# Turning the own probabilities ahead of the older unit's values in a software-pipelined attention

## The diff under test

In the round's list of TensorE and in that of ScalarE, the step flip of unit r-3 now stands ahead of the step values of unit r-4. Nothing else is changed: the tail behind the last round, and the lists of VectorE, GpSimd and the queues, stay as they are.

```diff
@@ layer2_attention_tensor
             pair(r)
         if r >= 5:
             output(r - 5)
+        if 0 <= r - 3 < UNITS:
+            flip(r - 3)
         if 0 <= r - 4 < UNITS:
             values(r - 4)
-        if 0 <= r - 3 < UNITS:
-            flip(r - 3)
         if 0 <= r - 2 < UNITS:
             attend(r - 2)
         if 0 <= r - 1 < UNITS:
```

## The computation

```python
def _gqa(q, k, v):
    scale = 1.0 / np.sqrt(q.shape[-1])
    scores = jnp.einsum('bsghd,btgd->bghst', q, k) * scale
    p = jax.nn.softmax(scores, axis=-1)
    return jnp.einsum('bghst,btgd->bsghd', p, v)
...
core = _gqa(q, k, v).reshape(b, s, nh * d)        # q, k: projected from rounded x, then layer norm
...
xout = _gqa(qx, kx, vx).reshape(b, s, nh * d)     # kx, vx from the context
cat = jnp.concatenate([core, xout], axis=-1)
catq = _div_clamp_fp8(cat, proj_smooth)           # rounds to fp8
return jnp.einsum('bsi,oi->bso', catq, wproj) * (proj_in_scale * proj_w_scale)
```

## The kernel as it stood

| | before |
|---|---|
| median of 3 runs | 1061.99 us |
| profiled execution | 1066.27 us, span 1064.9 us |
| TensorE busy | 954.1 us (90%) |
| VectorE busy | 739.8 us (69%) |
| ScalarE busy | 656.4 us (62%) |
| GpSimd busy | 502.4 us (47%) |
| mean granted TensorE clock | 0.95 |

### Profiler output for the unedited kernel

The page is one execution under the profiler, slowest core; times in us unless marked ns, Lnnn a source line. Parts: engine busy times, 40 slices in busy tenths (PEclk is TensorE's granted clock), DMA queues, the critical chain, the costliest instruction groups (busy, mean ns, idle before and its releaser), DMA issues.

```text
span 1064.9 us, 17881 instructions
## 1 busy us (share of the span) xinstructions
PE 954.1 (90%) x5718; PEld 788.5 (74%) x5718; DVE 739.8 (69%) x1986; ACT 656.4 (62%) x1837; POOL 502.4 (47%) x553
## 2 busy tenths in 40 slices
PE   6989966889987987689999999999999989998997
PEld 5766644457875746668898889888888768687885
DVE  6564223777563467869998989898988598677344
ACT  2655531343343567759898989999988563653353
POOL 1417872366553553325444545455433155544463
PEclk9889998879989999879999999999999999998999
DMA  9506986500048662020202020202000081006774
GB/s 381 184 20 195 221 209 183 184 2 1 1 154 306 224 208 99 1 65 1 66 1 66 1 66 1 66 1 66 19 18 1 1 257 28 1 2 223 252 266 166
DMA packets 60333, 111.93 MB, mean 105 GB/s; under 512 B 13744, under 2 KB 38160, under 8 KB 58704
## 3 DMA queue, kind: packets, MB, share of 16 engines
q1 hardware_dynamic: 51328, 93.09, 26.2%
q0 software_dynamic: 8912, 17.70, 6.2%
HBM read 81.29 MB, written 29.22 MB: 104 GB/s over the span
## 4 chain that ended last, share of the span: by engine, by line
PE 50%; DVE 19%; ACT 13%; DMA 7%; issue 6%; POOL 4%; SPq 1%; DVEq 0%; ACTq 0%; POOLq 0%
PE bank L203 25%; PE bank L212 9%; DMA sum<-f_ys,f_index 3%; PE bank L2920 3%; ACT a_p L3324 3%; ACT a_p L3282 2%; ACT a_p L3332 2%; ACT a_qt L3307 2%; PE bank L1965 2%; PE bank L2970 2%; DVE stats L242 2%; PE bank L1459 1%; PE bank L2930 1%; PE bank L1453 1%; DVE a_top L3129 1%
## 5 line engine op out<-in xcount | busy, mean ns | idle before, releaser
L3436 POOL TENSOR_TENSOR a_p<-a_p,a_tot 128x128 f32<-128x128 f32 x64 | 50.7, 810 | 204.6 <-DVE a_tot L3077 204.6
L203 PE MATMUL bank<-a_w_high,a_in 128*128 128x256 f32 x384 | 99.4, 296 | 12.6 <-DVE a_in L2355 8.2
L203 PE MATMUL bank<-a_w_low,a_in 128*128 128x256 f32 x384 | 96.0, 287 | 0.0
L203 PEld LDWEIGHTS bank<-a_w_high,a_in 128*128 128x128 f32 x384 | 75.4, 196 | 14.1 <-issue 7.9
L212 PE MATMUL bank<-const 128*128 128x128 f32 x398 | 56.7, 301 | 23.7 <-DVE x L1188 10.4
L203 PEld LDWEIGHTS bank<-a_w_low,a_in 128*128 128x128 f32 x384 | 75.5, 197 | 0.0
L3324 ACT ACTIVATE a_p<-bank,a_top 128x256 f32<-128x256 f32 x128 | 59.3, 484 | 22.7 <-DVE a_top L3129 20.2
L212 PEld LDWEIGHTS bank<-const 128*128 128x128 f32 x398 | 51.5, 157 | 28.4 <-DVE x L1188 10.7
L203 PE MATMUL bank<-a_proj_high,a_catq 128*128 128x256 f32 x256 | 66.4, 296 | 4.6 <-DVE a_catq L2355 4.4
L3129 DVE TENSOR_REDUCE a_top<-bank 128x2 f32<-128x512 f32 (+1 forms) x96 | 57.2, 601 | 18.8 <-PE bank L2920 14.7
L203 PE MATMUL bank<-cols,a_kv 128*128 128x256 f32 x256 | 65.1, 399 | 4.5 <-ACT a_kv L3268 4.5
(11 more groups left out here) (456 smaller groups left out, 2953.7 us busy)
## 6 DMA issues: line engine op xcount, KB each, us to landing
experts<-in_experts SPq DMA_DIRECT2D x49, 384.0 KB, 4.6
f_expert<-in_experts SPq DMA_DIRECT2D x31, 384.0 KB, 5.6
third_shelf<-in_groups SPq DMA_DIRECT2D x8, 768.0 KB, 5.9
f_got<-f_xs SPq DMA_DIRECT2D x10, 516.0 KB, 8.4
third_shelf<-in_groups SPq DMA_DIRECT2D x8, 512.0 KB, 3.6
f_got<-f_ys SPq DMA_DIRECT2D x8, 512.0 KB, 5.2
f_xs<-blank_zero SPq DMA_DIRECT2D x1, 3999.0 KB, 21.6
l_expert<-in_experts SPq DMA_DIRECT2D x10, 384.0 KB, 7.6
```

What stands on the lines that cost most here:

```text
L203: ins = pe.matmul(out, lhs, rhs, start=start and n == 0, stop=stop and n == len(pairs) - 1, skip_group_check=shared)
L3436: g_.tensor_tensor(cross_probs(m, ti), cross_probs(m, ti), over(m.tot[n % 2][:, first:first + HPG], SC), ALU.mult).then_inc(*s["cross_weig ...
```

## Timing with the edit

The kernel now needs 3.7% more time.

The change made the kernel slower: 1097.74 us, the median of 4 runs (1096.43 to 1100.89), against 1061.1 us before in the same comparison. The ratio is 1.0369 with a 95% interval of 1.0329 to 1.0409.

The account below looks back on a forecast made before the run. TensorE was taken to bound the third attention; after the change, a loop through other engines makes rounds 13.81 us against 12.63. 26 x 1.18 = 31 us, plus possible longer stands and clock loss, gave 1093 us, range 1079 to 1106.

Parts of the forecast that it names:

- The stand: Second half of the turns on TensorE, waiting for ScalarE's query write out of bank 3: some 1.2 us a round.
- The other way that the prediction named: Query write runs ahead in most rounds, only the a_kv wait goes: about 1058 us; faster 0.05, within half a per cent 0.05.
- the wait for keys and values: Values on TensorE wait for a_kv of ScalarE, 3.5 us in 13 waits over 350 us; first-half turns can cover it.
- The step of the prediction: Third attention: 1.18 us more per round, in 26 of the 28 rounds that have both steps, 31 us.
- the loop: Query write, second turns, values, scores, rounding, statistics, query write through several engines: 13.81 us a round against 12.63.
- the idle gaps may cost some clock: TensorE's idle time might lower its granted clock; with some longer stands, a reason for 1093 us, no size of its own.

## Looking back

### Why the prediction was right, and what in its sum was luck

The prediction was slower, 1093 us in a range of 1079 to 1106; the kernel took 1097.74 us against 1061.1.

**The main cause is one PSUM bank, not the order of the steps.** The prediction said that the second half of the turns, put ahead of the values, would meet ScalarE's write of the normalised queries, which still reads bank 3. That is what happened: TensorE waited for that write 28 times, 40.3 us in all, a wait that the kernel before does not have. It is shown from two sides. With the whole changed order kept and only the bank of the second half changed to one that was free (with the waits that belong to it), the kernel took 1051.31 us. With the bank kept and only the second half put back behind the values, it took 1050.43 us. Both are faster than the kernel before (1059.23 us in that comparison). With TensorE's list exchanged alone the loss stayed (1108.01 us); with ScalarE's alone it was gone (1062.13 us, 0.4% over before).

**The stand is not given back, because it closes a loop.** The prediction added up query write, second turns, values, scores, rounding, statistics and query write again to 13.81 us a round. The round that it had read in the kernel before lasted 13.86 us in the kernel after, the mean of 23 rounds was 13.87, and the chain of waits runs through just these pieces. TensorE's matmuls behind the waiting turns did not pass it: the values started at 607.02, right behind turns that started at 606.45 after a wait of 1.49 us. The Trainium skill says so in "PSUM — Partial Sum Buffer", section "Engine vs sequencer instructions": matmuls start and complete in the order of the program. The trace agrees by those numbers.

The other way that the prediction named, that the query write runs ahead of the turns and only the wait for keys and values goes (about 1058 us), did not come: in that round the first half of the turns started at 604.23 and the query write at 604.80.

**The balance.** Of the 40.3 us of the new wait, 4.4 are the part of the wait for keys and values that the first half of the turns now covers (7.3 to 2.9 us). Another 3.9 stand in place of a wait for VectorE's copy of the cross probabilities, in the three rounds in which VectorE also makes the ternary weights; with the changed order and a free bank that wait is back (4.2 us), so it is the stand that hid it, not the order. That leaves 32.0. From the first query write to the last addition of an output the two traces differ by 481.7 - 449.2 = 32.5 us (399.6 to 881.3 after, 407.0 to 856.2 before).

**The size, and the luck in it.** The step of the prediction was 1.18 us more a round, 26 times, 31 us. It had one round, 12.63 us before, and its growth forecast was nearly that of this round: 1.23 us. That this one round could stand for all was luck. Over 23 rounds, from VectorE's addition of the output of unit 4 to that of unit 27, the mean was 12.60 us before and 13.87 after, 1.27 more; but single rounds went from 0.5 us shorter to 1.8 longer. In a quiet group of four the rounds were 12.69, 12.11, 11.58 and 12.62 us and grew by 1.74, 1.76, 1.77 and 1.26; 26 rounds like their mean would be some 42 us. Two rounds in which VectorE had held TensorE up took 14.04 and 14.80 us before and 14.04 and 14.28 after, so they lost nothing.

Two terms were off without harm. The stand was priced at some 1.2 us and measured 1.44 on the mean, but it did not enter the sum, which went by the loop. And 29 rounds have both steps (4 to 32), not 28; the stand came in 28 of them, also in the first (1.01 us), which had been left out, and not in the second, where TensorE had itself just waited 3.58 us for the first rounded output.

The forecast step is thus 31 us, that of the traces over the third attention 32.5, and that of the medians 36.6 us (35 to 43 by the interval of the ratio). The last two can't be set against each other: the profiled execution before the change took 1066.27 us, 5 us over the median and more than any other execution of that kernel, and the one after it 1096.43, the fastest of its four. Outside the third attention, where nothing was changed, the traces differ too: the first query write came at 397.6 to 407.0 us in the six kernels traced. Where the remaining 4 us of the medians lie is open.

**Two smaller points.** That the idle gaps may cost some clock was wrong: in the kernel after the granted clock was 1.00 in each 60 us window from 500 to 860, with TensorE busy 52.9 to 54.3 us of them. And that the turns of the first half cover the wait for keys and values was right: with only this half ahead of the values the kernel was 0.8% faster than before (ratio 0.9918, 1050.43 against 1059.23 us), with TensorE busy for 60.00 us of 620 to 680. The prediction had seen 3.5 us in that wait; from the first to the last addition of an output the traces give 4.4 us (328.7 us before, 324.3 with one half ahead). The medians give 9 us, and the rest was not taken apart: up to the first addition the two traces differ by 16.1 us, but 9.4 of these lie ahead of the first query write, where the kernels are the same, and in the first rounds the granted clock differed (0.84 and 1.00 in 450 to 500).

The Trainium skill, "Perfetto Trace Analysis", section "Matmuls", advises to rotate independent groups of matmuls through different PSUM banks, so that the reads of one overlap the products of the next. The run with the free bank agrees: turns and query write ran side by side, and it took 1051.31 us where the changed kernel took 1097.74.

### What to carry to other kernels

When a step is moved forward in an engine's list, look at each wait inside it, not only at its data: a wait for a buffer that another step still reads, met for free at the old place, can become a stand for all that follows. Cut the step at that wait and move only the part ahead of it, or give the other part a buffer that is free by then; here either turned a loss of 3.7% into a gain of 0.8%. And price a round by the mean of all the rounds of the stage: here single rounds grew by anything from -0.5 to 1.8 us, a quiet group of four by 1.63 on the mean, and all 23 by 1.27.

### What the runs showed that was not expected

TensorE idled for 1.4 us in each round and its granted clock stayed at 1.00 (the level of 2.4 GHz) from 500 to 860, with 52.9 to 54.3 us busy of 60. In the first rounds, from 420 to 450, it was lower in each of the six kernels (0.77 to 0.93, with 21.5 to 24.0 us busy of 30). Busy time alone does not tell which it will be: from 450 to 470 TensorE was busy for 16.42 of 20 us both in the changed kernel and in the one with only half of the turns ahead, and the granted clock was 0.81 in the one and 1.00 in the other.

Exchanging TensorE's list alone is worse than exchanging both (1108.01 against 1097.74 us): ScalarE's older order on top of TensorE's new one added 0.46 us a round (13.87 to 14.33 us). The copies of the turned probabilities then stand between the values and the exponentials, and VectorE waits for the exponentials, 8.9 us in 21 waits between 500 and 800 against 0.6 in 3.
